# The mask and FFN weight loads, and VectorE's work on them, placed at another point of a fused attention and FFN kernel

## The diff under test

The four loads (mask, maskT, w1, w2) leave the head of SyncE's queue and become one task, `load_late`, at step -4.5. VectorE's conversion of the mask goes from step -20 to step 6, the weights' mean from -19 to 9, their quantization from -18 to 10. On SyncE `load_late` stands behind block 1's scratch writes (steps -7 and -6) and the first group's maxima (-5.5), ahead of block 1's `read_k` and `read_q` (-4 and -3).

```diff
     add(-20.5, "load_second", 0, 0)
     add(-20.5, "load_rest", 0, 0)
-    add(-20, "mask", 0, 0)
-    add(-19, "weight_mean", 0, 0)
-    add(-18, "quant_w", 0, 0)
+    add(-4.5, "load_late", 0, 0)
+    add(6, "mask", 0, 0)
+    add(9, "weight_mean", 0, 0)
+    add(10, "quant_w", 0, 0)
...
             sp.dma_start(proj[:, 2:8, :], projT[:, 2:8, :]).then_inc(proj_in[1], 16)
-            sp.dma_start(mask_i[:, :, :], mask.rearrange("(t p) k -> p t k", p=128)).then_inc(mask_in, 16)
-            sp.dma_start(maskT_i[:, :, :], maskT.rearrange("(t p) q -> p t q", p=128)).then_inc(mask_in, 16)
             place_zeros(0, 0, kq_read[0])
-            sp.dma_start(w1_sb[:, :], w1T).then_inc(ffn_in, 16)
-            sp.dma_start(w2_sb[:, :, :], w2T.rearrange("(c p) n -> p c n", p=128)).then_inc(ffn_in, 16)
...
+                    elif kind == "load_late":
+                        sp.dma_start(mask_i[:, :, :], mask.rearrange("(t p) k -> p t k", p=128)).then_inc(mask_in, 16)
+                        sp.dma_start(maskT_i[:, :, :], maskT.rearrange("(t p) q -> p t q", p=128)).then_inc(mask_in, 16)
+                        sp.dma_start(w1_sb[:, :], w1T).then_inc(ffn_in, 16)
+                        sp.dma_start(w2_sb[:, :, :], w2T.rearrange("(c p) n -> p c n", p=128)).then_inc(ffn_in, 16)
```

## What the kernel has to compute

```python
x = x + xattn0(ctx, ctx, layernorm(x), Wv, Wk, Wq, Wo, bo)          # no mask
x = x + ffn0(layernorm(x), ...)     # the kernel does: two layernorms, gamma and beta
# second attention, masked:
scores = jnp.einsum('bhqd,bhkd->bhqk', Q, K) / np.sqrt(D_K)
scores = jnp.where(mask == 0, -jnp.inf, scores)
x = x + softmax(scores) @ V @ w_o.T + b_o
# second FFN, on weights quantized once to -1, 0, 1:
scale = 1.0 / jnp.clip(jnp.mean(jnp.abs(w)), 1e-05)
wq = jnp.clip(jnp.round(w * scale), -1, 1) / scale                   # w1 and w2
x = x + bit_linear(silu(depthwise_conv1d(bit_linear(layernorm(x), w1))), w2)
```

## The kernel as it stood

| what | value |
|---|---|
| time of the profiled kernel, median of 3 runs | 365.95 us |
| span of the profiled execution | 363.0 us |
| PE (TensorE) busy | 301.5 us, 83% |
| DVE (VectorE) busy | 264.8 us, 73% |
| ACT (ScalarE) busy | 211.2 us, 58% |
| PE and DVE busy, 60 to 80 us | 19.51 us and 15.44 us of 20 |
| first `sm` tile | at 25.61 us, after 7.10 us of waiting for qst<-q_scratch |
| first `st` of step 0 | at 43.74 us |
| `pv` of steps 0, 1, 2, 3 | at 47.73, 49.27, 51.58, 53.20 us |
| loads of mask and maskT | 512 KB each, 6.1 and 7.8 us from issue to landing |
| loads of w1 and w2 | 256 KB each, 6.9 and 7.1 us from issue to landing |
| chain that ended last, shares of the span | PE 60%, DVE 12%, ACT 9%, DMA 7%, issue 7% |

### Its profile

One profiled execution on the slowest core, in us unless ns is written; L12 is line 12 of the kernel. 1 busy time (PEld: TensorE's weight loads), 2 busy tenths in 40 slices (PEclk: granted clock), 3 DMA queues, 4 the chain that ended last, 5 costly groups with the idle time before them and its releaser, 6 DMA issues.

```text
span 363.0 us, 6935 instructions
## 1 busy us (share of the span) xinstructions
PE 301.5 (83%) x2328; PEld 147.7 (41%) x2370; DVE 264.8 (73%) x688; ACT 211.2 (58%) x457; POOL 99.8 (28%) x215
## 2 busy tenths in 40 slices
PE   2418699997999999999998978999999888988442
PEld 1303344353445544544453434544454434434231
DVE  3869677876777996686789697787658887643673
ACT  2202267665676677465666758475555866686543
POOL 8936206102621673043405000063301000100100
PEclk9999899999999999999999999999999999999755
DMA  7999941271242084115041500020450000000000
GB/s 214 244 215 120 275 70 67 68 121 27 89 87 90 3 218 103 45 48 128 3 103 56 122 0 2 16 90 0 102 91 0 3 0 3 15 3 2 0 13 16
DMA packets 24402, 26.08 MB, mean 72 GB/s; under 512 B 2864, under 2 KB 21680, under 8 KB 23600
## 3 DMA queue, kind: packets, MB, share of 16 engines
q1 hardware_dynamic: 24096, 25.51, 30.7%
q10 hardware_dynamic: 272, 0.13, 0.1%
HBM read 13.44 MB, written 9.96 MB: 64 GB/s over the span
## 4 chain that ended last, share of the span: by engine, by line
PE 60%; DVE 12%; ACT 9%; issue 7%; DMA 7%; SPq 2%; POOL 2%; another core or an unknown queue 0%; DVEq 0%; ACTq 0%
PE st L799 14%; PE pv L831 14%; PE sm L816 10%; PE st L796 7%; DMA qst<-q_scratch 4%; ACT probs L504 4%; DVE masked L623 3%; PE side L848 2%; DVE row_max L620 2%; PE side L860 1%; DMA ctx_sb<-ctxT 1%; PE side L876 1%; PE side L881 1%; PE side L917 1%; PE side L856 1%
## 5 line engine op out<-in xcount | busy, mean ns | idle before, releaser
L504 ACT ACTIVATE probs<-st 128x512 f32<-128x512 f32 x256 | 138.8, 591 | 8.6 <-PE st L799 8.2
L623 DVE CUSTOM_DVE_ANT_0 masked<-sm,mask_max 128x512 bf16<-128x512 f32 x128 | 86.5, 688 | 32.0 <-PE sm L816 24.7
L620 DVE TENSOR_REDUCE row_max<-sm 128x1 f32<-128x512 f32 x128 | 84.6, 687 | 32.9 <-PE sm L816 27.9
L799 PE MATMUL st<-qst,kst 128*128 128x256 bf16 x512 | 99.5, 276 | 8.9 <-ACT probs L504 3.8
L816 PE MATMUL sm<-kst,qst 128*128 128x512 bf16 x231 | 90.4, 392 | 10.7 <-DMA qst<-q_scratch 6.2
L831 PE MATMUL pv<-probs,vst 128*32 128x256 f32 x1024 | 81.8, 391 | 1.0
L799 PEld LDWEIGHTS st<-qst,kst 128*128 128x128 bf16 x512 | 42.7, 98 | 60.7 <-ACT probs L504 18.4
L796 PE MATMUL st<-mask_exp,id 128*128 128x512 bf16 x111 | 42.7, 385 | 3.2 <-ACT probs L504 2.7
L471 POOL CAST max_parts<-row_max 128x8 bf16<-128x8 f32 x32 | 6.4, 201 | 123.2 <-DVE row_max L623 89.9
L816 PEld LDWEIGHTS sm<-kst,qst 128*128 128x128 bf16 x256 | 25.1, 99 | 23.1 <-DVE row_max L620 9.2
L831 PEld LDWEIGHTS pv<-probs,vst 128*32 128x32 f32 x1024 | 20.1, 108 | 32.7 <-issue 22.4
(11 more groups left out here) (119 smaller groups left out, 348.1 us busy)
## 6 DMA issues: line engine op xcount, KB each, us to landing
kst<-k_scratch SPq DMA_DIRECT2D x16, 384.0 KB, 5.6
k_scratch<-k_parts SPq DMA_DIRECT2D x8, 384.0 KB, 2.7
qst<-q_scratch SPq DMA_DIRECT2D x16, 192.0 KB, 5.3
k_scratch<-k_parts SPq DMA_DIRECT2D x8, 256.0 KB, 3.0
q_scratch<-q_parts SPq DMA_DIRECT2D x8, 192.0 KB, 2.2
kst<-minus SPq DMA_DIRECT2D x8, 128.0 KB, 9.0
qst<-zeros SPq DMA_DIRECT2D x16, 64.0 KB, 6.6
k_scratch<-k_parts SPq DMA_DIRECT2D x8, 128.0 KB, 2.8
```

The source lines that it names most:

```text
L504: nc.scalar.activation(probs[step % NP][:, 2 * odd:2 * odd + 2, :], st[half % NST][:, :, :], ACT.Exp, scale=SCALES[layer]).then_inc(exp_do ...
L620: nc.vector.tensor_reduce(m_out, sm[count % 2][:, :], X, ALU.max).then_inc(max_taken, 1)
L623: nc.vector.tensor_tensor_reduce(masked[:, n % 2, :], sm[count % 2][:, :], mask_max[:, n // HG, :], 1.0, MASK_EXP, ALU.add, ALU.max, m_out ...
L799: ins = nc.tensor.matmul(st[n % NST][:, g, :], ks[:, h % 8, 128 * kt:128 * kt + 128], qs[:, h, :], start=layer == 0, stop=layer == 0 or g ...
```

## Measured

The kernel now needs 3.1% more time.

The changed kernel takes 377.06 us (375.22 to 379.95, 4 runs) beside 366.02 us: a ratio of 1.0313, 95% interval 1.0245 to 1.0381, or 9 to 14 us more. The four runs lie in two pairs, 375.22 and 375.50, 378.63 and 379.95 us. The profiled execution is one of the longer pair: it is 376.8 us long, 13.8 us more than that of the kernel before.

A forecast was written before the change was run, and what follows sets the result against it. The prediction took TensorE, busy 19.5 of 20 us where VectorE's work now falls, as the bound. Its terms, 2.5 + 2.4 + 3 - 0.5 = 7.4 us, were taken as 6: 372 us, range 365.5 to 377.

The forecast's parts named there:

- The head gains about 0.5 us: Ahead of the first score tile: removing the four loads and VectorE's work on them frees hardly any waited-for read, about 0.5 us.
- The loads push block 1's read of its keys and queries, and the maxima behind it, to about 54 us: SyncE's queue from about 40.7 us: 1.57 MB needs about 5 us, so reads end near 54 instead of 49.5 us.
- TensorE wants them at about 51 to 53 us, and stops for about 2.5 us: At block 1's read and the second group's maxima: TensorE needs both at about 51 to 53 us, stopping about 2.5 us.
- The mask stops TensorE for 2.4 us: VectorE's late mask work takes 4.0 us; two buffers carry TensorE about 1.6 us, so it stops about 2.4 us.
- The weights cost about 3 us: VectorE's late weights' work takes 5.1 us in two parts, with TensorE waiting for the sums, about 3 us.
- From 7.4 us I took off 1.4: Whole kernel: the sum of 7.4 us was taken as 6, since part may fall into waits already there.
- The other outcome that was weighed, 365 us with an earlier first tile: If loads delay the first context load and VectorE catches up: first tile 2 us earlier, TensorE loses 1 us, 365 us.

## Review

### Why the prediction had the side right and the size wrong

The main cause: the four loads, issued ahead of the second head group's maxima, hold a 2 KB transfer back, and TensorE, which had no slack there, stands 5.15 us where it stood 0.46. Issued a second time in that place, with nothing else moved, the loads alone make the kernel 6.6 us slower; issued 4 us later, behind the maxima, they cost nothing that could be measured. The second cause is about as large: VectorE's work on the mask and the weights, late alone, costs 6.4 us, in stops of TensorE and in a lower clock behind one of them. Together the change costs 11.0 us (366.02 to 377.06), where 6 were forecast.

- *The head gains about 0.5 us, since the loads end before the scratch write and VectorE's work before the first tile.* The mechanism held; there is simply no gain: the first score tile comes at 25.65 us, at 25.61 before.
- *The loads push block 1's read of its keys and queries, and the maxima behind it, to about 54 us.* Right: `st` goes on at 54.58 us.
- *TensorE wants them at about 51 to 53 us, and stops for about 2.5 us.* This is the step that failed. TensorE wanted the maxima at 49.4 us. Before the change it wanted them at 50.6 us and went on at 51.04, after a wait of 0.46; now it was there 1.2 us earlier, since step 0's `st` started at 42.58 instead of 43.74 us. The need was put at the `pv` of steps 2 and 3 (51.58 and 53.20 us), but `st` of step 4 runs ahead of them. The term of 2.5 us measured 4.7, and 6.3 with the clock. And it is the maxima alone that count: with block 1's read ahead of the loads the wait was still 6.20 us.
- *No term for the clock.* Behind the wait the granted clock is 0.50, TensorE's lower level of 1.2 GHz, for 4.5 us, with 24 matmuls where 35 ran at 2.4 GHz. That adds 1.6 us. The Trainium skill says in "TensorE: Matmul & The Clock Gate", section "What's actually happening", that the throttled state is the default and activity releases it; the trace agrees, with the clock at 0.50 behind 5.15 us of standing and at 1.00 again from 60 us, once the matmuls have run on. The cost could be read before: in the kernel before TensorE stood 2.40 us for the first group's maxima, and from 44 to 46 us behind it the granted clock was 0.50.
- *The mask stops TensorE for 2.4 us.* Too much, though the total of the mask late alone, 1.4 to 3.3 us, looks like it: that is luck. The stop in that trace is 0.91 us, and 0.55 us in the changed kernel, where the conversion took 2.6 us instead of 4.0. Some 0.8 us of the rest is a lag that came ahead of the mask's work, from a longer wait for the maxima.
- *The weights cost about 3 us.* Too little. Their quantization late alone costs 3.9 to 7.1 us, 3.5 of it over the quantization in the trace: the stop is 1.56 us, and the clock then falls too. With mask, mean and quantization late, TensorE stops for 2.13 and 1.35 us at the weights and the lower clock adds 1.3 us, 4.8 us in all. How much of that the mean alone would cost wasn't tried.
- *From 7.4 us I took off 1.4, since part might fall into waits that are there already.* Taking something off was sound, though its size isn't clear of the noise: the late work alone and the loads alone cost 6.4 and 6.6 us, 13.0 together, beside the 11.0 measured (an interval of 9 to 14). In the changed kernel the quantization fell in part where TensorE ran at the lower clock, and stopped it for 0.63 us instead of the 1.35 us with the work alone late. Later nothing is made good: the lag of 13.5 us at block 3's scratch write is 13.8 us at the end. Too small was the sum of 7.4 us, from which the 1.4 were taken.

The other outcome that was weighed, 365 us with an earlier first tile, did not come: the first tile came no earlier, and VectorE did not catch up in its idle time.

### What to carry to other kernels

Before bulk loads are moved in a shared queue, look at the small transfers issued behind them and at the wait that each already ends: where an engine waited 0.5 us for 2 KB, the 1.57 MB put ahead cost 4.7 us of waiting, and 6.6 us at the end. An issue place a few microseconds later, behind the small transfer, can be free, as it was here. Work moved from a stretch in which every engine waits for a transfer into one where TensorE is busy 19.5 of 20 us costs its stops, and a stop of about 1.5 us can cost as much again through the clock. Before such a move, look in the trace for what the clock did behind the stops that are there already.

### What the runs showed of the hardware

- Transfers of one queue kept their order in effect: the second maxima, their issue over at 45.35 us behind 1.2 MB of reads, released TensorE 5.7 us later, at 51.04; in the changed kernel, behind those reads and 1.57 MB of loads, it was 8.4 us, from 46.2 to 54.58. The Trainium skill says in "DMA: Bandwidth & Descriptors", section "Queues, rings and completion order", that each transfer engine consumes the descriptors of a ring in order; the traces agree.
- One stop of 1.56 us by TensorE was followed by 3.9 us at a granted clock of 0.59, another of 1.35 us, 2.3 us after the clock had come back, by none.
- The conversion of the mask to f32, the same instruction each time, took 1.91 us at the head of the kernel before and 0.77 us in its late place. At the head GpSimd clears a buffer beside it:

```profile
14.73 1.83 POOL L436 MEMSET vst<- 128x2048 f32 x1
```

  It starts at 15.20 us, under this GpSimd instruction, and ends at 17.11 us, 0.55 us behind it. So it goes in the other traces: with VectorE's work alone late GpSimd's instruction ends at 58.01 us and the conversion, begun at 57.41, at 58.55; in the changed kernel it is 63.47, 63.26 and 64.03 us. In these traces it took about 0.55 us and whatever was left of GpSimd's instruction. The Trainium skill says in "SBUF — State Buffer", section "Who interferes with whom", that VectorE in some of its modes and GpSimd shut each other out of a shared pair of ports. That fits these durations, but no run here took GpSimd's work away.
